# Dilated attention scores of two head pairs in one product, from a compact array that POOL sums and DVE turns twice

**Trace summary.** How to read it: one execution, slowest core, us unless ns; L and a number is a source line. 1 busy time by engine, 2 the same in 40 slices (tenths; PEclk the granted TensorE clock), 3 DMA queues, 4 the chain that set the end, 5 groups by cost and what they waited for, 6 DMA issues and landing times.

```text
span 621.2 us, 16364 instructions
## 1 busy us (share of the span) xinstructions
PE 521.2 (84%) x4586; PEld 404.6 (65%) x4587; DVE 381.1 (61%) x1549; ACT 336.8 (54%) x1204; POOL 387.5 (62%) x596
## 2 busy tenths in 40 slices
PE   2888898888888888987249999999999999994994
PEld 2555555555555555554128888888888888883873
DVE  1468877777877777774414555555555556552553
ACT  2266566566656666655015666666666666660112
POOL 6453566666666666556726777777777778773441
PEclk9999999999999999998558999999999999996998
DMA  9299999995222222222344555565656656657993
GB/s 200 90 329 252 304 344 368 338 337 175 74 74 84 79 75 75 78 86 96 110 155 148 180 184 177 178 185 183 188 169 187 187 171 183 186 168 295 423 418 95
DMA packets 80539, 118.48 MB, mean 191 GB/s; under 512 B 13043, under 2 KB 70269, under 8 KB 78464
## 3 DMA queue, kind: packets, MB, share of 16 engines
q1 hardware_dynamic: 63808, 78.63, 42.0%
q0 software_dynamic: 13824, 37.78, 16.7%
q10 hardware_dynamic: 2880, 1.74, 1.0%
HBM read 56.07 MB, written 66.22 MB: 197 GB/s over the span
## 4 chain that ended last, share of the span: by engine, by line
PE 44%; POOL 16%; issue 14%; DVE 10%; DMA 7%; ACT 6%; ACTq 1%; SPq 1%; POOLq 1%; DVEq 0%
PE bank L794 17%; POOL queues L529 11%; PE bank L810 11%; PE bank L786 7%; DMA out<-fin 3%; ACT pr L871 3%; PE bank L804 3%; DVE kP L1046 3%; DMA wall<-results 2%; PE bank L608 1%; PE bank L598 1%; POOL rz L492 1%; POOL rz L486 1%; ACTq L300 1%; PE bank L659 1%
## 5 line engine op out<-in xcount | busy, mean ns | idle before, releaser
L553 POOL DMA_INDIRECT results<-ys,wcol x152 | 150.1, 988 | 26.0 <-POOL pscrap L542 23.9
L529 POOL DMA_INDIRECT queues<-x,xidx x128 | 128.0, 1000 | 37.1 <-issue 37.1
L794 PE MATMUL bank<-wall,xtT 128*128 x616 | 128.1, 332 | 0.1
L871 ACT ACTIVATE pr<-bank,nmax 128x128 f32<-128x128 f32 x256 | 90.9, 371 | 28.3 <-DVE nmax L1023 27.9
L794 PEld LDWEIGHTS bank<-wall,xtT 128*128 128x128 f32 x616 | 99.7, 196 | 0.5 <-issue 0.5
L962 ACT ACTIVATE ys<-bank,wcol 128x256 f32<-128x256 f32 x152 | 72.1, 474 | 45.0 <-PE bank L810 45.0
L810 PE MATMUL bank<-wall,hT 96*128 x304 | 91.3, 381 | 0.0
L1234 DVE SCALAR_TENSOR_TENSOR tg<-th,bank 128x96 f32<-128x96 f32 x154 | 39.2, 254 | 80.5 <-ACT th L956 79.7
L786 PEld LDWEIGHTS bank<-ident,xt 128*128 128x128 f32 x310 | 59.3, 198 | 37.8 <-issue 19.0
L786 PE MATMUL bank<-ident,xt 128*128 128x128 f32 x310 | 63.9, 288 | 23.2 <-DMA xt<-queues 11.8
L950 ACT COPY xtT<-bank 128x256 f32<-128x256 f32 x155 | 56.7, 366 | 25.4 <-PE bank L786 23.3
(11 more groups left out here) (187 smaller groups left out, 892.6 us busy)
## 6 DMA issues: line engine op xcount, KB each, us to landing
xt<-queues SPq DMA_DIRECT2D x162, 160.0 KB, 2.3
results<-zeros SPq DMA_DIRECT2D x16, 1024.0 KB
wall<-results SPq DMA_DIRECT2D x16, 1024.0 KB, 13.7
queues<-zeros SPq DMA_DIRECT2D x2, 1760.0 KB
wall<-in_L_ffn_w_gate SPq DMA_DIRECT2D x4, 768.0 KB, 11.8
wall<-in_L_ffn_w_up SPq DMA_DIRECT2D x4, 768.0 KB, 13.8
wall<-in_L_ffn_w_down SPq DMA_DIRECT2D x4, 768.0 KB, 14.3
results<-ys,wcol POOLq DMA_INDIRECT x152, 2.7
```

Source lines behind the costliest of these rows:

```text
L529: pool.indirect_dma_start(xg, bass.IndirectOffsetOnAxis(ap=xidx[:, par, k:k + 1], axis=0), x2[:, par, :], None, bounds_check=last_row, oob ...
L553: pool.indirect_dma_start(yr, bass.IndirectOffsetOnAxis(ap=wcol[:, u, 1:2], axis=0), ys[:, u, :], None, bounds_check=last_y, oob_is_err=Fa ...
L794: ins = pe.matmul(bank[2 + u % 2][:, 0:2 * INTER].rearrange("p (g i) -> p g i", g=2), xtT[:, u % 2, kk, :], wall[:, bass.ds(e, GU)].rearrange(
L871: ins = act.activation(pr[:, g % 2, q, :], pS[g % 2][:, q * P:(q + 1) * P], ACT.Exp, bias=nmax[:, 4 * g + q:4 * g + q + 1], accum_out=den[ ...
```

**Old kernel.**

- median of three runs: 621.72 us
- profiled execution, its own time: 622.97 us
- span of its trace: 621.2 us
- PE busy: 521.2 us (84%)
- DVE busy: 381.1 us (61%)
- ACT busy: 336.8 us (54%)
- POOL busy: 387.5 us (62%)
- stretch 150 to 250 us: PE, DVE, ACT, POOL busy: 87.5, 79.5, 63.3, 62.7 us
- granted PE clock there, of full speed: 1.00

**Task.**

```python
w, r, H, hd = (SEG, DILATION, NUM_HEADS, HEAD_DIM)      # 64, 2, 16, 16
xs = x.reshape(B, nseg, w, H, hd).transpose(0, 1, 3, 2, 4)
offsets = jnp.arange(H) % r
idx = offsets[:, None] + jnp.arange(s)[None, :] * r     # even heads: even tokens, odd heads: odd
g = jnp.take_along_axis(xs, idx[None, None, :, :, None], axis=3)
scores = jnp.einsum('bnhqd,bnhkd->bnhqk', g, g) * scale
attn = jax.nn.softmax(scores, axis=-1)
out = jnp.einsum('bnhqk,bnhkd->bnhqd', attn, g)
```

**Modification.** POOL adds the two halves of each pair in `gm` (one of them is zero) into `gB`: the head that owns the group stands in one place whatever its parity. `gB` holds, for two pairs, the columns [pair 0, zero, zero, pair 1] of 16 features each. DVE turns it in full (`gT`: 64 columns for two pairs, block-diagonal) and the two filled parts alone (`gc`: 32 columns for two pairs). PE then multiplies `gc` (32 rows as weights) with `gT` (64 columns): one product gives the scores of two pairs, 16 products a batch in place of 32. `gB` is double-buffered and cleared once at the start. What reads the scores is unchanged.

```diff
-        gT = sb("gT", [P, D])
+        gB = sb("gB", [P, 2, PAIRS // 2, 4, HD])
+        gT = sb("gT", [P, PAIRS // 2, 2 * GR])
+        gc = sb("gc", [P, PAIRS // 2, GR])
...
                 pool.tensor_tensor(gm[:, par, :], xs[:, bass.ds(a, 1), :].rearrange("p a d -> p (a d)"),
                                    own[:, :], ALU.mult).then_inc(poolA.sem, 1)
+                halves = gm[:, par, :].rearrange("p (j i s c) -> p j i s c", i=2, s=DIL, c=HD)
+                pool.wait_ge(poolA.sem, poolA.at(a, "gm"))
+                if there(a - 2):
+
+                    pool.wait_ge(dveA.sem, dveA.at(a - 2, "gc"))
+                pool.tensor_tensor(gB[:, par, :, 0:4:3, :], halves[:, :, :, 0, :], halves[:, :, :, 1, :], ALU.add
+                                   ).then_inc(poolA.sem, 1)
...
+            put(pool.memset, gB[:, :, :, :, :].rearrange("p a j n c -> p (a j n c)"), 0.0)
...
-                pe.wait_ge(dveA.sem, dveA.at(a, "gT"))
+                pe.wait_ge(dveA.sem, dveA.at(a, "gc"))
                 pe.transpose(pC[:, 0:P], ct[:, par, :], ident[:, :]).then_inc(peA.sem, 1)
-                for j in range(PAIRS):
+                for j in range(PAIRS // 2):
                     for g in range(NG):
-                        blk32 = gT[GR * g:GR * (g + 1), j * 32:(j + 1) * 32]
-                        ins = pe.matmul(pA[GR * g:GR * (g + 1), D + j * 32:D + (j + 1) * 32], blk32, blk32,
+                        rows = slice(GR * g, GR * (g + 1))
+                        ins = pe.matmul(pA[rows, D + j * 64:D + (j + 1) * 64], gc[rows, j, :], gT[rows, j, :],
                                         start=True, stop=True, tile_position=(GR * g, GR * g))
...
-                dve.wait_ge(poolA.sem, poolA.at(a, "gm"))
-                dve.transpose(gT[:, :], gm[:, par, :]).then_inc(dveA.sem, 1)
+                dve.wait_ge(poolA.sem, poolA.at(a, "gB"))
+                dve.transpose(gT[:, :, :].rearrange("p j t -> p (j t)"),
+                              gB[:, par, :, :, :].rearrange("p j n c -> p (j n c)")).then_inc(dveA.sem, 1)
+                dve.transpose(gc[:, :, :], gB[:, par, :, 0:4:3, :]).then_inc(dveA.sem, 1)
```

More of the change, by code:

```diff
@@ L43 @@
 FIRST_CONST = 4
-B_CONST = FIRST_CONST + 23
-N_CONST = 50
+B_CONST = FIRST_CONST + 24
+N_CONST = 51
 assert MAXB % UN == 0
@@ L224, in build @@
         actX = Steps(sem("actX"), "r a")
-        dveA = Steps(sem("dveA"), "gT max sub sum inv turn own scale add stats aggr")
-        poolA = Steps(sem("poolA"), "gm ct")
+        dveA = Steps(sem("dveA"), "gT gc max sub sum inv turn own scale add stats aggr")
+        poolA = Steps(sem("poolA"), "gm gB ct")
         kept = sem("kept")
```

**Predicted.** The prediction took one loop of DVE and POOL to bound the front, with no engine full. It summed 621.7 + 3.8 + 0.5 - 0.3 = 625.7 us and predicted 625.5 us, range 621.5 to 628.5 us.

**Effect.** Change in run time: +1.2%.

The changed kernel takes 629.57 us (median of nine runs, 627.74 to 631.31), the kernel before 621.94 us beside it (ten runs): 1.0122 times as long, 95% interval 1.0102 to 1.0141, or 7.6 us. The profiled execution took 628.90 us, with a span of 627.1 us. Forecast were 625.5 us with a range up to 628.5.

The account below looks back on a forecast made before the run.

Parts of the forecast that it names:

- what bounds the front: Front: one loop of DVE and POOL sets the period, 16.8 us a step; DVE work between x1 and first maxima is paid every step.
- PE's smaller part brings nothing: Small score products on PE, 0.75 us each step: at most a part saved, counted as nothing in the steps.
- the way in which PE's shorter part would have outweighed gc: Rival in the steps: scores and turned reciprocals 0.4 us earlier each, kernel at 619.5 us; faster by over 0.5% given 0.08.
- gc's own price: DVE's second transpose, right behind gT in the loop: estimated 0.25 us, between half and all of 0.43 us.
- 15 times: 3.8 us: DVE's second transpose in the loop: its estimated 0.25 us paid 15 times, adding 3.8 us.
- POOL's sum, the prologue: POOL's added sum, about 0.4 us: free in the steady steps' idle time, 0.5 us once in the prologue.
- PE's first products: PE's score products in the first step, where PE is on the chain: perhaps 0.3 us saved.

**Why the prediction was wrong.**

**The main cause.** The change made the kernel 7.6 us slower (629.57 against 621.94 us), because DVE's second transpose, gc, delays a small DVE operation behind it, pickb (which marks the experts that a row picks), to a place where it is held up: 0.45 us into POOL's last scatter of the step, with POOL's multiplication gm waiting behind. pickb then takes 0.67 us in place of 0.18, in 11 of 16 batches. In each of ten like steps of the trace this is 0.485 us, against 0.19 us for gc itself, of 0.68 us in all. Over the whole front the two traces differ by 6.7 us, a little less than ten times that, since the kernel before loses time in its first full step, too (17.83 us against 17.43). Where the other 0.9 us of the 7.6 lie isn't shown: the stretch behind the last batch alone took 317.1 and 315.5 us in two traces of the kernel before. Three runs show the cause. With gc moved behind pickb the kernel took 624.05 us. With gc in its place and pickb in the form that also sums its row, it took 623.44 us. And the kernel before, with nothing added but a transpose of gc's size, took 628.77 us, 1.0123 times its 621.22, where the whole change gave 1.0122.

**Right: what bounds the front.** I took a loop of DVE and POOL as the bound, in which all that DVE does between the layer norm x1 and the first maxima is paid in each step. It is so: x1 still waits for POOL's root (8.2 us of idle over six steps), and DVE's added transpose, for which PE never waits in the steady steps, lengthened each of them.

**Right, as far as shown: PE's smaller part brings nothing.** PE's products fell from 4.5 to 3.9 us over six steps, 0.1 us a step. No run has them alone. With them and POOL's sum, but without gc, a steady step took 16.87 us against 16.78 before, so the way in which PE's shorter part would have outweighed gc was not seen.

**Nearly right: gc's own price.** I took 0.25 us, between half and all of the 0.43 us of the larger one. Its record is 0.262 us long, but the records of DVE's operations overlap, and it delays what follows by 0.19 us.

**The step that failed: "15 times: 3.8 us".** This term took gc's estimated 0.25 us as the whole price of a step, and gave it to 15 of them. I counted the added operation by its length alone, as if everything behind it moved along unchanged. DVE's work from x1 on and POOL's last two scatters start from the same root on POOL, so a delay on DVE changes which operations of the two run side by side. pickb stood 0.25 us behind the start of a 0.97 us scatter; 0.2 us later in it, it is held until the scatter is over and gm has begun. The time per step grew by 0.68 us and not by 0.25: gc's own 0.19 us, and 0.485 us for pickb, for which the sum had no term. A warning stood in the trace of the kernel before: its first full step took 17.83 us and the others 16.78, and in it pickb took 0.56 us, 0.56 us behind the start of the same scatter. The same pickb with two lengths is a sign to ask what runs beside the long one.

The Trainium skill, in "SBUF — State Buffer", section "Who interferes with whom", says that VectorE and GpSimd share a pair of SBUF ports as an exclusive lock, which whoever issues first has "for the whole instruction", and that copies, casts and `tensor_scalar`, where their operands allow it, can take it, "not the form that also writes out its accumulator". The trace agrees as far as the forms go: the plain form took 0.67 us and the accumulating one 0.19 us at the same place. If the scatter's record is taken for its instruction, the trace doesn't agree with the rest: pickb started 0.25 us into the recorded scatter and took 0.18 us. The measurement decides: the scatter's record is longer than its hold on pickb.

**The small terms: POOL's sum, the prologue, PE's first products.** I charged POOL's sum 0.5 us once, in the prologue, and nothing in the steps, and took 0.3 us off for the products of the first step (they stand on the chain of the prologue; the rows of 150 to 250 us that I named for it don't show that). On the chain of waits of the prologue the sum took 0.52 us, as charged. The products took 0.82 us there, against 1.01 before, but 1.00 us in the kernel without gc, so the 0.3 us are not borne out. The times are too coarse for terms of this size: put into the kernel before by itself, the sum with its prologue made no difference that can be told (622.13 against 621.83 us, ratio 0.999 to 1.0023). In the steady steps of the changed kernel the sum cost nothing, but by luck. With the sum and the wider products but without gc the kernel took 623.71 us, and there two short DVE operations behind pickb, which run beside the sum and the copy ct behind it, got longer: one that counts the picks from 285 to 324 ns and one that weights them from 168 to 221, so that a step took 0.09 us more. In the changed kernel they are not touched, as the held pickb has moved them out of the sum's way. The costs of the parts therefore don't simply add up: 7.6 us for the extra transpose alone and 2.5 us for the rest (of which these two account for 0.9), and 7.6 us for both.

**Open.** What exactly holds pickb. At 0.45 us behind the start of the scatter it is held where POOL's multiplication gm follows, and where nothing follows it isn't: so in one batch of the changed kernel (263.25 us, 0.18 us) and in one of the kernel before with the added transpose (263.54 us, 0.18 us). At 0.58 us it is held without gm as well, until the scatter's end (289.25 us in the kernel before, 0.40 us). So both the scatter and gm seem to have a part in it. No run moved or dropped gm, and how the hold divides between them isn't shown. Open is also what the other 1.6 us of the kernel without gc are.

**What to carry to other kernels.**

When an operation is added to a loop of two engines, its own delay need not be all that it costs: put the two timelines side by side, shift the one, and look which short operations come to lie beside the other engine's scatters. One group with two different lengths at equal shapes, even in a single step, can show where such a place is. If the added operation can stand elsewhere in its engine's order, behind the sensitive one, most of the loss can be had back (629.6 to 624.1 us here), and a change of the sensitive operation's form does as much (623.4 us).

**What the runs showed of the hardware.**

- A plain `tensor_scalar` of DVE from SBUF to SBUF, 128 x 32, took 0.18 us up to 0.38 us behind the start of POOL's indirect DMA of 0.97 us, and 0.65 to 0.68 us at 0.44 to 0.46 us with a POOL operation queued behind (0.18 us at 0.45 us with none). The form with an accumulator took 0.19 us at 0.44 us.
- Another plain `tensor_scalar`, x1 (128 x 256), was longer too in the prologue of the kernel before, beside POOL's gm: 0.81 us at 36.97 us and 0.76 us at 52.50 us, where it takes 0.47 us in the steady steps and 0.41 us at 20.31 us.
- DVE operations with two inputs in SBUF, beside a POOL sum and a POOL copy that read SBUF, got 0.04 and 0.05 us longer (285 to 324, 168 to 221 ns); started 0.1 us later against the sum, 0 and 0.03 us (284 and 194 ns).
- Twice the columns with half the products: 194 ns for one of 32 x 32 and 217 ns for one of 32 x 64, and 4.5 and 3.9 us for all of six steps. Half as many products with as many columns in all took 13% less time.
